# Exponentials without a bias where a bound on a window's scores allows it, and loads and casts issued in another order

### What is the reference?

```python
Q = (X @ W_q + b_q) * (1/32); K = (X @ W_k + b_k) * (1/32); V = X @ W_v + b_v
Q, K, V = (t.reshape(n, heads, l, d) for t in (Q, K, V))     # 16 heads of 64, l = 8192
scores = einsum('neax,nebx->neab', Q, K)
A = softmax(scores, axis=2)                 # for each key, over all l queries
out = diagonal(A)[..., None] * V            # only the diagonal of A
out = out.reshape(n, l, hid) @ W_o + b_o
```

```python
x = x + attention(layernorm(x))
h = layernorm(x); e = argmax(h @ Wr.T + br)
x = x + relu(h @ W1[e].T + b1[e]) @ W2[e].T + b2[e]
```

### What does the change do?

The exponentials of a row can go without a bias: the numerator exp(score on the diagonal) is then computed for itself (NUM) and multiplied with one over the sum. VectorE takes the largest absolute value of every row of Q and K (and of the swapped K), TensorE multiplies the two columns of maxima to one number, and VectorE compares it with 60 (FLAT). ScalarE does the first 18 rows of the first window and the first 2 of each other with the bias, loads FLAT into a register and branches: without the bias if the bound holds, or with it from there on. Where the bias is used the numerator is exp(0).

Beside that, the first five constants are issued by ScalarE's queue instead of by SyncE's after x. The next window's x and the first window's residual rows are issued before the later constants, after the K weights have landed, and GpSimd's weight casts wait for these residual rows and constants. VectorE scales the two biases after the first layer norm instead of before it, and in the first window the first key block is projected before the last two query blocks.

```diff
+LIMIT = 60.0
+PLAIN = (18, 2, 2, 2)
@@ tensor: the bound; order of the first projections
+            def bound(w):
+                b = bank()
+                e.wait_ge(vQK, w + 1)
+                e.matmul(PS[0:1, b, 0:1], QM1[:], KM1[:], start=True, stop=True).then_inc(pM, 1)
+                MARK["b", w] = kM
+                yield 1
...
+                if c == DC:
+                    yield from pause(2)
+                    yield from bound(w)
...
-            for _ in chain(*[xlt(0, i) for i in range(4)], *[proj(0, 0, c) for c in range(DC)],
-                           proj(0, 1, 0), swap_k(0, 0), diag(0, 0)):
+            for _ in chain(*[xlt(0, i) for i in range(4)], *[proj(0, 0, c) for c in range(6)],
+                           proj(0, 1, 0), proj(0, 0, 6), swap_k(0, 0), diag(0, 0), proj(0, 0, 7)):
@@ scalar
+            for sb, srcap in first_loads:
+                e.dma_start(out=sb[:], in_=srcap).then_inc(sINA, 16)
+            def exps(w, r, less):
+                t0, gb = divmod(r, NG)
+                for i, size in enumerate(SLOTS[r % 2]):
+                    n = SPH * w + SPB * r + i
+                    b0 = (n % 2) * 4
+                    e.wait_ge(pSCR, n + 1)
+                    scores = PS[:, b0:b0 + size, :].rearrange("p a b -> p (a b)")
+                    if less:
+                        e.activation(EO[n % 2][:, 0:size * 512], scores, AF.Exp,
+                                     bias=NEGD[:, w % 2, t0, gb:gb + 1],
+                                     accum_out=ZC[:, w % 2, r, i:i + 1]).then_inc(aE, 1)
+                    else:
+                        e.activation(EO[n % 2][:, 0:size * 512], scores, AF.Exp,
+                                     accum_out=ZC[:, w % 2, r, i:i + 1]).then_inc(aE, 1)
+            def numerators(w, a, b, less):
+                e.activation(NUM[:, w % 2, :, :].rearrange("p t g -> p (t g)")[:, a:b],
+                             NEGD[:, w % 2, :, :].rearrange("p t g -> p (t g)")[:, a:b],
+                             AF.Exp, scale=0.0 if less else -1.0)
+            def begin(w):
+                for r in range(PLAIN[w]):
+                    if r < NG and r % 2 == 0:
+                        e.wait_ge(vM, MARK["d", w, r // 2])
+                    if r % NG == NG - 1 or r == PLAIN[w] - 1:
+                        numerators(w, r // NG * NG, r + 1, True)
+                    exps(w, r, True)
+            def rest(w, less):
+                for r in range(PLAIN[w], 64):
+                    if r == PLAIN[w] or r % NG == 0:
+                        numerators(w, r, (r // NG + 1) * NG, less)
+                    exps(w, r, less)
+            done, flat = e.alloc_register("done"), e.alloc_register("flat")
+            e.reg_mov(done, 0)
+            with ExitStack() as inner:
+                for w in range(NR):
+                    begin(w)
+                    e.wait_ge(vM, MARK["b", w])
+                    e.reg_load(flat, FLAT[0:1, w:w + 1])
+                    inner.enter_context(e.If_eq(flat, 1))
+                    rest(w, False)
+                    e.reg_mov(done, w + 1)
+            with e.If_lt(done, NR):
+                for w in range(NR):
+                    if w > 0:
+                        with e.If_lt(done, w):
+                            begin(w)
+                    with e.If_lt(done, w + 1):
+                        rest(w, True)
@@ vector: query, swap_k, the bound, tail
+                e.wait_ge(vM, kM)
+                e.reduce_max(QMX[:, w % 2, mc:mc + 1], QB[w % 2][:, mc, :], axis=AX,
+                             apply_absolute_value=True)
...
+                e.reduce_max(KMX[:, w % 2, 0, c:c + 1], KB[w % 2][:, c, :], axis=AX,
+                             apply_absolute_value=True)
+                e.wait_ge(vM, kM - 1)
+                e.reduce_max(KMX[:, w % 2, 1, c:c + 1], KS[w % 2][:, c, :], axis=AX,
+                             apply_absolute_value=True)
+
+            def bound(w):
+                step(e.reduce_max(QM1[:], QMX[:, w % 2, :], axis=AX))
+                e.reduce_max(KM1[:], KMX[:, w % 2, :, :].rearrange("p s c -> p (s c)"),
+                             axis=AX).then_inc(vQK, 1)
+                b = bank()
+                e.tensor_scalar(FLAT[0:1, w:w + 1], PS[0:1, b, 0:1], LIMIT, None,
+                                ALU.is_le).then_inc(vM, 1)
...
-                e.tensor_copy(DGT[:], ZS[:]).then_inc(vDG, 1)
+                e.tensor_tensor(DGT[:], ZS[:], NUM[:, w % 2, t, :], ALU.mult).then_inc(vDG, 1)
...
-            e.wait_ge(sINA, N_INA)
-            step(e.tensor_scalar(BQS[:], BQS[:], SCALE, None, ALU.mult))
-            step(e.tensor_scalar(BKS[:], BKS[:], SCALE, None, ALU.mult))
             for tc in range(4):
                 tile_moments(0, tc)
...
+            e.wait_ge(sINA, N_INA)
+            step(e.tensor_scalar(BQS[:], BQS[:], SCALE, None, ALU.mult))
+            step(e.tensor_scalar(BKS[:], BKS[:], SCALE, None, ALU.mult))
@@ sync
             load_xa(0)
-            for sb, srcap in first_loads:
-                e.dma_start(out=sb[:], in_=srcap).then_inc(sINA, 16)
+            e.wait_ge(sW[1], 16)
+            load_xa(1)
+            for tc in range(4):
+                load_xr(0, tc)
...
-            load_xa(1)
-            for tc in range(4):
-                load_xr(0, tc)
@@ gpsimd, before the experts' weight casts
             e.wait_ge(sW[3], 16)
+            for tc in range(4):
+                e.wait_ge(sXR[tc], 16)
+            e.wait_ge(sINB, N_INB)
```

More of the change, by code:

```diff
@@ L121, in build_nc @@
         NEGD = S("NEGD", [P, 2, 4, NG], F32)
+        NUM = S("NUM", [P, 2, 4, NG], F32)
+        QMX = S("QMX", [P, 2, DC], F32); KMX = S("KMX", [P, 2, 2, DC], F32)
+        QM1 = S("QM1", [P, 1], F32); KM1 = S("KM1", [P, 1], F32)
+        FLAT = S("FLAT", [P, NR], I32)
         BN6 = S("BN6", [P, 2, 6], F32)
@@ L180, in build_nc @@
         pM = sem("pM"); vM = sem("vM")
+        vQK = sem("vQK")
         pSCR = sem("pSCR"); aE = sem("aE"); vPR = sem("vPR")
@@ L646, in key @@
                     swap_k(w, c - 1)
+                if c == DC:
+                    bound(w)
             def value(mc):
@@ L746, in _ @@
             xlt(3)
-            for c in range(DC):
+            e.wait_ge(sINA, N_INA)
+            step(e.tensor_scalar(BQS[:], BQS[:], SCALE, None, ALU.mult))
+            step(e.tensor_scalar(BKS[:], BKS[:], SCALE, None, ALU.mult))
+            for c in range(6):
                 query(0, c)
             key(0, 0)
+            query(0, 6)
             swap_k(0, 0)
+            query(0, 7)
             ring, base = ONE_BANK, kM
```

### What does the profiler show before the change?

How to read it: one execution, slowest core, us unless ns; L and a number is a source line. 1 busy time by engine, 2 the same in 40 slices (tenths; PEclk the granted TensorE clock), 3 DMA queues, 4 the chain that set the end, 5 groups by cost and what they waited for, 6 DMA issues and landing times.

```text
span 2839.3 us, 31237 instructions; the slowest of 8 cores (2830.4 to 2839.3 us)
## 1 busy us (share of the span) xinstructions
PE 2197.8 (77%) x10515; PEld 831.5 (29%) x10592; DVE 519.6 (18%) x1201; ACT 2158.7 (76%) x2721; POOL 144.9 (5%) x201
## 2 busy tenths in 40 slices
PE   3877677877776877778687877767676699999997
PEld 1222111211111212112111212101011477777775
DVE  3222111212111212221111211101010222222221
ACT  0999999999999999999999999999998111111110
POOL 0000000000000000000100000000000111110100
PEclk9787676768667675766676768555565799999998
DMA  9999999999999999999000000030000477777762
GB/s 186 142 108 117 122 121 120 122 119 113 118 122 123 119 118 123 114 119 115 13 19 1 19 1 19 8 122 12 1 12 0 165 255 261 251 247 257 251 242 73
DMA packets 38161, 324.54 MB, mean 114 GB/s; under 512 B 8784, under 2 KB 9680, under 8 KB 25712
## 3 DMA queue, kind: packets, MB, share of 16 engines
q0 software_dynamic: 16224, 157.39, 47.1%
q1 hardware_dynamic: 21776, 165.05, 16.8%
HBM read 443.70 MB, written 159.73 MB: 213 GB/s over the span
## 4 chain that ended last, share of the span: by engine, by line
ACT 47%; PE 37%; issue 13%; DVE 1%; DMA 1%; SPq 0%; POOL 0%; DVEq 0%; ACTq 0%; POOLq 0%
ACT EA L539 24%; ACT EB L539 23%; PE PS L498 10%; PE PS L510 10%; PE PS L421 9%; PE PS L262 4%; PE PS L377 1%; PE PS L283 1%; PE PS L472 1%; DMA GM<-c_gm 1%; PE PS L352 0%; PE PS L458 0%; DVE BN L586 0%; DMA out_t<-VB,PAD 0%; PE PS L367 0%
## 5 line engine op out<-in xcount | busy, mean ns | idle before, releaser
L421 PE MATMUL PS<-AR 64*128 64x512 bf16 x4096 | 1107.3, 526 | 518.1 <-ACT EA L539 291.2
L539 ACT ACTIVATE EA<-PS,NEGD 128x1536 bf16<-128x1536 f32 (+1 forms) x640 | 1122.5, 1754 | 22.8 <-PE PS L421 20.5
L539 ACT ACTIVATE EB<-PS,NEGD 128x1536 bf16<-128x1536 f32 x640 | 1012.9, 1583 | 25.5 <-PE PS L421 24.4
L421 PEld LDWEIGHTS PS<-AR 64*128 64x128 bf16 x4096 | 171.7, 99 | 1213.9 <-issue 1211.7
L262 PE MATMUL PS<-XLT,WR 128*128 128x512 bf16 x707 | 282.2, 482 | 18.8 <-issue 11.0
L551 ACT ACTIVATE AR<-PS,B1C 128x320 bf16<-128x320 f32 x128 | 67.5, 527 | 274.1 <-PE PS L498 227.9
L510 PE MATMUL PS<-AR,WR 128*128 128x320 bf16 x1664 | 229.9, 299 | 0.0
L498 PE MATMUL PS<-AR,WR 128*128 128x320 bf16 x1600 | 224.3, 301 | 1.0 <-DVE AR L788 1.0
L557 ACT ACTIVATE XR<-PS,B2C 128x320 f32<-128x320 f32 x32 | 16.9, 527 | 270.7 <-PE PS L510 270.7
L510 PEld LDWEIGHTS PS<-AR,WR 128*128 128x128 bf16 x1664 | 162.1, 98 | 61.9
L498 PEld LDWEIGHTS PS<-AR,WR 128*128 128x128 bf16 x1600 | 157.5, 98 | 62.5 <-issue 1.3
(11 more groups left out here) (101 smaller groups left out, 1032.1 us busy)
## 6 DMA issues: line engine op xcount, KB each, us to landing
w1b<-w1t POOLq DMA_DIRECT2D x64, 1024.0 KB, 19.2
w2b<-w2t POOLq DMA_DIRECT2D x64, 1024.0 KB
WR<-w2b SPq DMA_DIRECT2D x26, 2048.0 KB
WR<-w1b SPq DMA_DIRECT2D x25, 2048.0 KB
XA<-w1b SPq DMA_DIRECT2D x7, 2048.0 KB
XA<-w2b SPq DMA_DIRECT2D x6, 2048.0 KB
XA<-x SPq DMA_DIRECT2D x16, 512.0 KB, 54.7
XR<-x SPq DMA_DIRECT2D x16, 512.0 KB, 53.9
```

The costliest lines, as they stand in the source:

```text
L421: mm = e.matmul(PS[:, (n % 2) * 4 + i, :], kb[w % 2][hp:hp + 64, gb // 2, t0 * P:(t0 + 1) * P], QB[w % 2][hp:hp + 64, ga // 2, :], start=T ...
L539: e.activation(EO[n % 2][:, 0:size * 512], PS[:, b0:b0 + size, :].rearrange("p a b -> p (a b)"), AF.Exp, bias=NEGD[:, w % 2, t0, gb:gb + 1 ...
```

### How long did it take before?

| | |
|---|---|
| Time before, median of 3 (lowest to highest) | 2843.64 us (2842.57 to 2848.65) |
| The profiled execution's own time | 2841.02 us |
| Its span (slowest core; all cores 2830.4 to 2839.3) | 2839.3 us |
| ScalarE busy, whole span | 2158.7 us (76%) |
| TensorE matmul busy, whole span | 2197.8 us (77%) |
| VectorE busy, whole span | 519.6 us (18%) |
| 640 + 640 exponentials (lines L539, EA and EB) | 1122.5 + 1012.9 us, mean 1754 and 1583 ns |
| their 1280 accumulator reads | 159.2 + 159.3 us, mean 249 ns, overlapped with the next exponential |
| 4096 score matmuls (L421) | 1107.3 us, mean 526 ns |
| Chain that ended last, share of the span | ACT EA 24%, ACT EB 23%, PE L498 10%, L510 10%, L421 9% |
| Loads of first constants issued by SyncE after x | 3.10 to 6.71 us; the last lands at 24.6 us |
| First exponential begins | 67.14 us |

### What did the forecast say?

The prediction took ScalarE's exponentials to bound the kernel until about 2188 us. It summed 2843.6 - 104 + 12 + 25 + 3 - 9 = 2771 us, lowered to 2765 for more TensorE clock, range 2735 to 2820 us.

### Faster or slower?

Run time went down by 3.3%.

| | before | after |
|---|---|---|
| Time, median (lowest to highest) | 2843.93 us (2842.57 to 2848.65, 4 runs) | 2754.86 us (2746.33 to 2829.05, 4 runs) |
| Ratio after to before, 95% interval | | 0.9674 [0.9646, 0.9702] |
| The profiled execution's own time, and span of its slowest core | 2841.02, 2839.3 us | 2752.49, 2750.6 us |
| First exponential begins (core 0) | 67.14 us | 51.81 us |
| Last exponential ends (core 0) | 2188.38 us | 2098.13 us |

By the medians the kernel is 89 us faster.

What follows compares the result with a forecast made beforehand.

Steps and rivals of the forecast that it cites:

- The main cause: ScalarE's exponentials in the attention stage: 1160 of them lose the bias operand at 0.09 us each, -104 us.
- the fixed 0.23 us of an exponential: ScalarE's time per exponential beside 0.84 ns a column; only a part of it can be the bias operand.
- the share of two fifths: Part of an exponential's fixed 0.23 us taken to be the bias operand, 0.09 us; no row priced it.
- strongest way to the other side: Exponentials without bias still read a zero column; reductions and branches delay scores by 20 us: 2855 us; chance of slower 0.03.
- The start: Before the first projection: constants land earlier from another queue, x then sets the start, -9 us.
- Numerators, register loads and branch: On ScalarE: about 20 small numerator exponentials and four register loads with a branch, +12 us.
- VectorE's reductions: New reductions on VectorE, run mostly in its idle time, +3 us.
- Waits for scores: ScalarE waiting for TensorE's score matmuls, whose slack is used up by projections between the scores, +25 us.
- TensorE's clock: A squeezed TensorE should be granted more clock, taking the forecast from 2771 to 2765 us.

### Why was the prediction right?

The forecast was 2765 us, with 2735 to 2820 us as its range; the kernel took 2754.86 us, against 2843.93 us before.

**The main cause.** The gain of 89 us comes from exponentials that read no bias operand, 1160 of the 1280. This was forecast at 0.09 us each, 104 us in all, from the fixed 0.23 us of an exponential. No row of the kernel before priced the operand, and the share of two fifths was a choice: that it came out right is not owed to the rows. The traces show a mean undelayed step of 1.426 instead of 1.518 us over 1536 columns and 1.858 instead of 1.946 us over 2048: 928 x 0.092 + 232 x 0.088 = 106 us. The Trainium skill (ScalarE: Activation LUTs, What ACT_TABLE_LOAD costs) states about 93 ns for each pointer operand; the traces agree, with 88 to 92 ns. That it is the operand is shown: with everything else of the change in place and the bias kept, the kernel took 2837.86 us; with a constant column of zeros in the place of the bias it took 2838.02 us. The zero column was the forecast's strongest way to the other side (no bias might still be read as a column of zeros). Had the program been built that way, the kernel would have gained only 6 to 9 us, a ratio of 0.9971 [0.9932, 1.001].

**The start.** It was forecast at -9 us and measured -15.3 us. That the constants land earlier and x then sets the start came true: VectorE's wait for a constant until 24.67 us is gone, and it waits for x instead. The size was too small, and the forecast does not say what its 9 us come from. If all of x had to be there first, VectorE would begin at 16.62 instead of 25.29 us, 8.7 us earlier. In fact it takes the statistics of x quarter by quarter while the rest arrives, at 6.78 us for the first and 16.62 us for the last, so that three of the four are out of the way when the last quarter lands, and the first projection comes 43.99 - 29.73 = 14.3 us earlier. A kernel with nothing but the new order of loads, casts and projections took 2828.8 us, ratio 0.9931 [0.9903, 0.996].

**Numerators, register loads and branch.** They were forecast at +12 us, and VectorE's reductions at +3 us. Run with the bias kept, the kernel with the whole check (maxima, bound, register loads, branches and numerators) took 2837.86 us, and the kernel with only the new order of loads 2828.8 us: the check costs 9 us. More than half of it is something that the forecast had not named. The next rows are ScalarE's timeline of the kernel after, at the branch in the first window (start us, duration us, engine, line, instruction; in brackets the idle time before it; L563 are the exponentials with a bias, L567 those without, L572 the numerators).

```profile
203.63 1.54 ACT L563 ACTIVATE EB<-PS,NEGD 128x1536 bf16<-128x1536 f32 x1 [0.24 <-PE PS L443]
...
205.27 1.28 ACT L572 ACT_TABLE_LOAD   x1
206.57 0.21 ACT L572 ACTIVATE NUM<-NEGD 128x14 f32<-128x14 f32 x1
206.69 1.43 ACT L567 ACTIVATE EA<-PS 128x1536 bf16<-128x1536 f32 x1
```

After the branch stands a new load of the exponential's table, 1.28 us; 206.69 - 203.63 = 3.06 us lie between two exponentials, where 1.52 us is usual. One line's rows in the kernel after show how often that happens, and what the numerators take (durations are least, median and greatest, in ns):

```profile
L572 ACT ACTIVATE NUM<-NEGD x20: 213/256/310, 180.5 to 1974.1; 128x16 f32<-128x16 f32 x12, 128x2 f32<-128x2 f32 x4, 128x14 f32<-128x14 f32 x4
L572 ACT ACT_TABLE_LOAD  x4: 1283/1283/1283, 205.3 to 1614.9; - x4
```

Four table loads are 5.1 us. A numerator moves the next exponential by only about 0.1 us. One of the three lines of reductions shows what each takes, on a VectorE with idle time enough (same columns):

```profile
L703 DVE TENSOR_REDUCE KMX<-AR x32: 674/676/677, 47.7 to 1573.5; 128x1 f32<-128x512 bf16 x32
```

In all 96 reductions of 0.68 us are 65 us of VectorE's work, and within the 9 us that all of the check costs.

**Waits for scores.** They were forecast at +25 us, because score matmuls leave TensorE only some 0.5 us of slack for other work. Count as delay what the step from one exponential's start to the next takes beyond the usual step. On core 0 the delays went from 68.5 to 98.6 us, 30 us more, of which about 8 us are the table loads, numerators and branches above; the other 22 us are the term that was forecast. Over all eight cores they went from 66 to 93 us in the mean, which leaves 19 us for it, and the profile's own waits for scores on core 0 grew by 16 us, from 45 to 61 us. That shorter steps make them is shown: without bias and without any check the delays were 92 us in the mean, where the kernel with only the new order of loads had 65 us. What they consist of can be read from the traces. The timeline of the kernel after shows such a wait in the second window (L443 are scores, L272 projections):

```profile
534.50 1.01 PE L443 MATMUL PS<-AR 64*128 64x512 bf16 x3 [0.90 <-ACT EA L567]
...
535.68 1.45 ACT L567 ACTIVATE EA<-PS 128x1536 bf16<-128x1536 f32 x1
535.85 1.06 PE L272 MATMUL PS<-XLT,WR 128*128 128x512 bf16 x2 [0.33 <-ACT EB L567]
...
536.84 1.03 PE L443 MATMUL PS<-AR 64*128 64x512 bf16 x3
...
537.96 1.45 ACT L567 ACTIVATE EB<-PS 128x1536 bf16<-128x1536 f32 x1 [0.74 <-PE PS L443]
538.34 0.63 PE L443 MATMUL PS<-AR 64*128 64x512 bf16 x4
```

Projection matmuls stand between two groups of scores. The second group is needed when the exponential that starts at 535.68 us ends, 1.45 us later, but it starts only at 536.84 us and takes 1.03 us; ScalarE sits idle 0.74 us. The granted clock belongs to it. These are two stretches of the kernel after, on either side of that place (from and to, length, busy time and count of TensorE's matmuls, its weight loads, VectorE, ScalarE and GpSimd; then the granted clock, DMA share and GB/s):

```profile
521.40:538.40 17.00, 15.76 (x57) 6.98 (x59) 6.90 (x24) 14.43 (x19) 0.49 (x1) 0.50 1.08 131
538.40:545.20 6.80, 5.35 (x32) 2.01 (x31) 2.71 (x5) 6.80 (x9) 0.49 (x1) 1.00 1.03 116
```

At 0.50 of full speed, the lower of TensorE's two levels, three score matmuls take 1.01 us, and ScalarE is busy for 14.43 of 17.00 us. At 1.00, from 538.4 us on, four take 0.63 us, and ScalarE is busy all the time, though other matmuls still stand between the scores. Sorted that way over the whole stage of core 0 (branches included, and counted from the median step, which gives 100 us of delay in place of 98.6), 88 of 100 us lie in the 383 steps at half clock with other work between the scores; 396 steps at full clock with other work have 2 us, and 392 steps at half clock with nothing but scores have 2 us. The other cores show the same (83 to 88% of the delays), and so does the kernel before (86 to 93%). So the waits come where both meet. No kernel was run that changes the one or the other, so their shares in the cause stay open. A reading, not shown apart: an exponential that is 0.09 us shorter makes each wait cost 0.09 us more, and places that just fitted begin to cost something. The count fits it: 159 steps of core 0 were delayed by 0.03 us or more before, and 279 after.

**TensorE's clock.** The forecast took 6 us off because a busier TensorE should be granted more clock. Core 0, the slowest, shows nothing of it, and what the clock gave in time was measured in no run. These are the attention stage's windows on core 0, before and then after (the figures after the engines' busy times are the granted clock, DMA share and GB/s):

```profile
67.00:2188.00 2121.00, 1569.21 (x5869) 378.06 (x5940) 350.28 (x896) 2072.73 (x2560) 78.17 (x143) 0.67 0.63 80
```

```profile
52.00:2098.00 2046.00, 1560.59 (x5873) 380.17 (x5947) 404.21 (x994) 1981.75 (x2583) 77.90 (x143) 0.67 0.66 84
```

TensorE's busy share went from 1569.21 / 2121 = 74% to 1560.59 / 2046 = 76%, and the granted clock is 0.67 in both. Four of the other cores gained 0.01: in the same windows the clock was 0.67 on five cores and 0.68 on three before, and 0.67 on two, 0.68 on five and 0.69 on one after. The missing operand goes with that: it was 0.66 or 0.67 on all eight cores with the check and the bias kept, and without the check it was 0.67 on all eight with the bias and 0.68 or 0.69 without it. So the direction was right and the size stays open. The sum without that term was 2771 us.

The terms on core 0, as measured: -106 us for the operand, +30 us of delays, -15 us at the start, +2 us after the attention, -89 us in all. The forecast was -79 us. It was short by 6 us at the start, by some 7 us for a check that was priced too high, by 3 us of waits and by 2 us for the operand; against that stand the 6 us for a clock that core 0's trace does not show and 2 us after the attention. So the mechanism was right, and part of how close the total came is luck: some 18 us of misses one way and 8 us the other.

### What carries over to other kernels?

Where one engine issues many instructions of the same size back to back, its fixed cost for each is worth taking apart by starts, not by durations: a column operand of ScalarE that the arithmetic can do without is 0.09 us for each instruction here, and a constant column is no saving. A speed-up of the bounding engine is paid back in part where its feeder has no slack, here 17 to 26 us of 106, nearly all of it where the feeder runs at half its clock and has other work to do. A branch on the bounding engine should be looked at in the trace for what the compiled program puts after it.

### What did the runs show of the hardware that was not expected?

The table of the exponential was loaded again after every one of the four branches, 1.28 us each, though nothing but exponentials had run before. A sixth load stands at 2145.8 us, at ScalarE's first instruction for the experts; it shows no cost, since what follows the attention takes 649 to 652 us on every core, before and after. The kernel before and the one without branches load a table once, before the first exponential. Whether the chip needs that or only the compiled program asks for it was not tried.

ScalarE's waits for scores stood almost only where TensorE was granted half its clock and had other work between the scores: 88 of 100 us on core 0, against 2 us at full clock with other work and 2 us at half clock without.

TensorE's granted clock over the attention stage rose by 0.01 on four of the eight cores when the exponentials became shorter, and not visibly on core 0 (0.67 both times). In the kernel without bias and check it was 0.69 on core 0. Its busy share there, 1546.15 / 2025 = 76%, looks the same as in the kernel after, but some 70 matmul records are missing from that trace of core 0 (5873 beside 5947 weight loads), so its share is nearer 77%. The row is the window of the attention stage of the kernel without bias and check.

```profile
52.00:2077.00 2025.00, 1546.15 (x5942) 373.19 (x5941) 351.15 (x900) 1962.87 (x2577) 78.66 (x143) 0.69 0.66 85
```
